# A fused attention and expert kernel: block tables split at entry 48, row loads three blocks ahead of the weight loads, one load for the tails

## What was changed

The second part of both tables begins at entry 48 instead of 41, and its loads start at entries 48, 56, 64 and 72. SyncE's loop runs three steps longer: in step i it loads the rows of block i and the weights of block i - 3, and the two tables are loaded in different steps. The eight tails are read by one load of eight values after the weights of block 29, and the eight blanks are issued two at a time after the weights of blocks 29 to 32, instead of one value load and one blank after each of the blocks 32 to 39.

```diff
+    LEAD = 3
...
+    SECOND = -(-SURE // CHUNK) * CHUNK
+    TABLE = SECOND + -(-PART_BLOCKS[1] // CHUNK) * CHUNK
...
-        expert_of = sb("expert_of", [1, BLOCKS], I32)
-        row_of = sb("row_of", [1, BLOCKS], I32)
+        expert_of = sb("expert_of", [1, TABLE], I32)
+        row_of = sb("row_of", [1, TABLE], I32)
...
+        def entry(i):
+            return i if i < PART_BLOCKS[0] else SECOND + i - PART_BLOCKS[0]
...
-                table[0:1, i:chunk(i)], engines=[engine], min_val=0, max_val=top,
+                table[0:1, entry(i):entry(i) + chunk(i) - i], engines=[engine], min_val=0, max_val=top,
...
-                def blank_tail(e):
+                def tails():
                     sp.wait_ge(tails_ok, 1)
-                    tail = sp.value_load(tail_of[0:1, e:e + 1], min_val=e * REGION, max_val=e * REGION + TOKENS)
+                    return nc.values_load_multi_w_load_instructions(
+                        tail_of[0:1, 0:E], engines=[mybir.EngineType.SP], min_val=0, ...)[1]
+
+                def blank_tail(tail):
                     sp.dma_start(sorted_dram[bass.ds(tail, P), :], blank[:, :]).then_inc(blanked, 16)
...
-                def load_block(i, expert, place_of):
+                def load_rows(i, place_of):
                     s = i % RING
                     if i >= RING:
                         sp.wait_ge(returned[s], i // RING * 16)
                     sp.dma_start(rows[s][:, :], sorted_dram[bass.ds(place_of, P), :]).then_inc(row_loaded[s], 16)
+
+                def load_w1(i, expert):
                     if i >= 4:
                         sp.wait_ge(mid_ps, 2 * i - 6)
-                    sp.dma_start(w1[s % 4][:, :], a["L0_ffn_exp_W1"][bass.ds(expert, 1)]...)
-                      .then_inc(w1_loaded[s % 4], 16)
+                    sp.dma_start(w1[i % 4][:, :], a["L0_ffn_exp_W1"][bass.ds(expert, 1)]...)
+                      .then_inc(w1_loaded[i % 4], 16)
...
-                for i in range(BLOCKS):
+                for i in range(BLOCKS + LEAD):
+                    n = i - LEAD
                     if i == 0:
                         wait_part(0)
                         sp.wait_ge(moe_loaded, (2 * E + 2) * 16)
                     if i == PART_BLOCKS[0]:
                         wait_part(1)
-                    if chunk(i):
-                        experts = table_part(mybir.EngineType.SP, expert_of, i, E - 1)
-                        places_of = table_part(mybir.EngineType.SP, row_of, i, SPARE + (GROUPS - 1) * P)
-                        at = i
-                    load_block(i, experts[i - at], places_of[i - at])
-                    if 0 <= i - (PART_BLOCKS[0] - E - 1) < E:
-                        blank_tail(i - (PART_BLOCKS[0] - E - 1))
+                    if i < BLOCKS:
+                        if chunk(i):
+                            places_of, placed = table_part(mybir.EngineType.SP, row_of, i, ...), i
+                        load_rows(i, places_of[i - placed])
+                    if n >= 0:
+                        if chunk(n):
+                            experts, at = table_part(mybir.EngineType.SP, expert_of, n, E - 1), n
+                        load_w1(n, experts[n - at])
+                    if n == 29:
+                        tail_rows = tails()
+                    if 0 <= n - 29 < E // 2:
+                        for e in range(2 * (n - 29), 2 * (n - 29) + 2):
+                            blank_tail(tail_rows[e])
...
-                    V.scalar_tensor_tensor(out=expert_of[:, SURE:BLOCKS], in0=block_e[:, 0:n], ...)
+                    V.scalar_tensor_tensor(out=expert_of[:, SECOND:SECOND + n], in0=block_e[:, 0:n], ...)
...
-                    V.scalar_tensor_tensor(out=row_of[:, SURE:BLOCKS], in0=block_i[:, 0:n], ...)
+                    V.scalar_tensor_tensor(out=row_of[:, SECOND:SECOND + n], in0=block_i[:, 0:n], ...)
```

More of the change, by code:

```diff
@@ L362, in _ @@
                     load(k % 2, k + 2)
-                def blank_tail(e):
+                def tails():
                     sp.wait_ge(tails_ok, 1)
-                    tail = sp.value_load(tail_of[0:1, e:e + 1], min_val=e * REGION, max_val=e * REGION + TOKENS)
+                    return nc.values_load_multi_w_load_instructions(
+                        tail_of[0:1, 0:E], engines=[mybir.EngineType.SP], min_val=0, max_val=(E - 1) * REGION + TOKENS,
+                        skip_runtime_bounds_check_because="an expert's count is at most TOKENS")[1]
+                def blank_tail(tail):
                     sp.dma_start(sorted_dram[bass.ds(tail, P), :], blank[:, :]).then_inc(blanked, 16)
@@ L380, in load_block @@
                     sp.dma_start(rows[s][:, :], sorted_dram[bass.ds(place_of, P), :]).then_inc(row_loaded[s], 16)
+                def load_w1(i, expert):
                     if i >= 4:
                         sp.wait_ge(mid_ps, 2 * i - 6)
-                    sp.dma_start(w1[s % 4][:, :], a["L0_ffn_exp_W1"][bass.ds(expert, 1)].rearrange("o p h -> (o p) h"))\
-                      .then_inc(w1_loaded[s % 4], 16)
+                    sp.dma_start(w1[i % 4][:, :], a["L0_ffn_exp_W1"][bass.ds(expert, 1)].rearrange("o p h -> (o p) h"))\
+                      .then_inc(w1_loaded[i % 4], 16)
                 def load_results(g):
@@ L395, in _ @@
                         wait_part(1)
-                    if chunk(i):
-                        experts = table_part(mybir.EngineType.SP, expert_of, i, E - 1)
-                        places_of = table_part(mybir.EngineType.SP, row_of, i, SPARE + (GROUPS - 1) * P)
-                        at = i
-                    load_block(i, experts[i - at], places_of[i - at])
-                    if 0 <= i - (PART_BLOCKS[0] - E - 1) < E:
-                        blank_tail(i - (PART_BLOCKS[0] - E - 1))
+                    if i < BLOCKS:
+                        if chunk(i):
+                            places_of, placed = table_part(mybir.EngineType.SP, row_of, i, SPARE + (GROUPS - 1) * P), i
+                        load_rows(i, places_of[i - placed])
[8 more added lines that the diff above has]
+                            blank_tail(tail_rows[e])
                 for s in range(RING):
@@ L1907, in second_table @@
                     dve.drain()
-                    V.scalar_tensor_tensor(out=expert_of[:, SURE:BLOCKS], in0=block_e[:, 0:n], scalar=float(2 * E - 1),
+                    V.scalar_tensor_tensor(out=expert_of[:, SECOND:SECOND + n], in0=block_e[:, 0:n], scalar=float(2 * E - 1),
                                            in1=second[:, 0:n], op0=ALU.min, op1=ALU.add)
@@ L1911, in second_table @@
                     dve.drain()
-                    V.scalar_tensor_tensor(out=row_of[:, SURE:BLOCKS], in0=block_i[:, 0:n], scalar=float(P),
+                    V.scalar_tensor_tensor(out=row_of[:, SECOND:SECOND + n], in0=block_i[:, 0:n], scalar=float(P),
                                            in1=block_r[:, 0:n], op0=ALU.mult, op1=ALU.add).then_inc(table_ok, 1)
```

## The program it belongs to

```python
x = x + xattn(layernorm(x), ctx_1024, ctx_1024, mask, ...)
x = x + attention(layernorm(layernorm(x)), Wq, Wk, Wv, Wp)   # causal, 64 tokens a sequence
logits = flat @ gate_W + gate_b                 # flat: the normalised tokens, 4096 x 128
top_v, top_i = jax.lax.top_k(logits, 2)
w = jax.nn.softmax(top_v, axis=-1)
for e in range(8):
    mid = jax.nn.gelu(flat @ exp_W1[e] + exp_b1[e], approximate=False)   # 128 -> 512
    y_e = mid @ exp_W2[e] + exp_b2[e]                                    # 512 -> 128
    out = out + w_full[:, e:e + 1] * y_e
```

## The kernel as it stood

| what | before |
|---|---|
| median of 3 runs | 573.14 us |
| profiled execution: own time / span | 570.31 / 567.4 us |
| PE busy, share of the span | 495.5 us, 87% |
| ScalarE, VectorE, GpSimd busy | 300.3, 369.4, 341.4 us |
| granted PE clock, mean | 0.966 |
| first-layer matmuls, L669 | 568, mean 285 ns |
| a block's eight matmuls of either layer on the chain, 490 to 500 us | 0.89 us |
| weight load `w1`, 79 issues | 256 KB each, 3.7 us from issue to landing |
| chain that ended last, by engine | PE 47%, DVE 17%, issue 9%, ACT 7%, SPq 5% |

### Its profile

The page is one execution under the profiler, slowest core; times in us unless marked ns, Lnnn a source line. Parts: engine busy times, 40 slices in busy tenths (PEclk is TensorE's granted clock), DMA queues, the critical chain, the costliest instruction groups (busy, mean ns, idle before and its releaser), DMA issues.

```text
span 567.4 us, 14148 instructions
## 1 busy us (share of the span) xinstructions
PE 495.5 (87%) x4446; PEld 406.0 (72%) x4446; DVE 369.4 (65%) x1162; ACT 300.3 (53%) x911; POOL 341.4 (60%) x416
## 2 busy tenths in 40 slices
PE   4887999999999999999998999899978787988890
PEld 3545767767777777777776776589967676888890
DVE  4766677787687687687587676845734453444465
ACT  3327457566477477477477265365734244444450
POOL 4837359448688688688668667425665654344441
PEclk9999899999999999999999999889997799999995
DMA  6930100101100200200000000156644455666876
GB/s 130 183 81 2 38 2 12 29 1 31 28 21 2 58 19 1 59 20 3 20 20 2 21 19 25 28 157 172 193 134 135 139 159 151 207 172 190 268 230 201
DMA packets 57851, 47.70 MB, mean 84 GB/s; under 512 B 15406, under 2 KB 44465, under 8 KB 57780
## 3 DMA queue, kind: packets, MB, share of 16 engines
q1 hardware_dynamic: 46930, 32.85, 21.9%
q0 software_dynamic: 4320, 8.47, 4.3%
q10 hardware_dynamic: 6530, 5.51, 3.1%
HBM read 35.18 MB, written 12.08 MB: 83 GB/s over the span
## 4 chain that ended last, share of the span: by engine, by line
PE 47%; DVE 17%; issue 9%; ACT 7%; SPq 5%; POOL 5%; DVEq 3%; DMA 3%; another core or an unknown queue 2%; ACTq 1%; POOLq 0%
PE bank L669 8%; PE bank L680 6%; PE bank L572 5%; PE bank L494 4%; PE bank L599 4%; ACT places L944 4%; PE bank L416 3%; PE bank L577 2%; PE bank L586 2%; DVE places L1688 2%; POOL rs L1255 2%; ACT mid L1067 2%; DVE mx L1720 2%; PE bank L487 2%
## 5 line engine op out<-in xcount | busy, mean ns | idle before, releaser
L1067 ACT ACTIVATE mid<-bank,b 128x128 f32<-128x128 f32 x284 | 81.7, 369 | 87.6 <-PE bank L669 54.8
L1411 POOL DMA_INDIRECT result_rows<-back,rows x71 | 69.5, 979 | 86.7 <-DVE back L1932 59.7
L669 PE MATMUL bank<-hT,w 128*128 128x128 f32 x568 | 81.5, 285 | 11.5 <-ACT mid L1067 8.1
L669 PEld LDWEIGHTS bank<-hT,w 128*128 128x128 f32 x568 | 72.5, 198 | 14.1 <-ACT mid L1067 7.1
L680 PE MATMUL bank<-w,mid 128*128 x568 | 78.9, 283 | 2.6 <-issue 2.6
L680 PEld LDWEIGHTS bank<-w,mid 128*128 128x128 f32 x568 | 71.6, 197 | 3.8 <-issue 3.3
L1399 POOL DMA_INDIRECT sorted_rows<-send,slot_u x64 | 64.2, 1003 | 16.3 <-issue 16.0
L1379 POOL TENSOR_TENSOR km<-kb,head 128x512 f32<-128x512 f32 x56 | 58.5, 1050 | 23.2 <-ACT kb L1004 13.3
L599 PEld LDWEIGHTS bank<-vbd,pT 128*128 128x128 f32 x512 | 64.2, 194 | 7.5 <-ACT pT L1029 4.1
L572 PE MATMUL bank<-km,qbd 128*128 128x512 f32 x128 | 67.1, 606 | 0.0
L599 PE MATMUL bank<-vbd,pT 128*128 128x36 f32 x512 | 64.8, 273 | 0.9 <-ACT pT L1029 0.9
(11 more groups left out here) (213 smaller groups left out, 986.2 us busy)
## 6 DMA issues: line engine op xcount, KB each, us to landing
w<-in_L_ffn_exp_W_dram SPq DMA_DIRECT2D x79, 256.0 KB, 3.7
rows<-sorted_rows SPq DMA_DIRECT2D x71, 65.0 KB
places<-result_rows ACTq DMA_DIRECT2D x12, 256.0 KB
places<-in_x_dram SPq DMA_DIRECT2D x8, 256.0 KB
places<-in_ctx_dram SPq DMA_DIRECT2D x8, 256.0 KB
out_dram<-acc ACTq DMA_DIRECT2D x8, 256.0 KB
result_rows<-back,rows POOLq DMA_INDIRECT x71
sorted_rows<-send,slot_u POOLq DMA_INDIRECT x64
```

The source lines that it names most:

```text
L669: last = pe.matmul(hidden[pair % 3][:, c % 2 * P:c % 2 * P + P], w1[s % 4][:, c * P:c * P + P], hT[s % 4][:, :], start=True, stop=True)
L1067: A(mid[s][:, c, :], hidden[(2 * i + c // 2) % 3][:, c % 2 * P:c % 2 * P + P], ACT.Gelu, bias=b1[:, bass.ds(expert, 1), c]).then_inc(mid_o ...
L1411: G.indirect_dma_start(out=result_dram, out_offset=bass.IndirectOffsetOnAxis(ap=rows[s][:, D:D + 1].bitcast(U32), axis=0), in_=back[i % BA ...
```

## Expected

PE was taken to set the pace in the expert blocks, about 1.9 us each. Late rows, 5 us, and table loads, 5 us, sum to 10 us, less 2 us for the weights: 565.0 us, range 559.0 to 572.0.

## Timing with the edit

The kernel after the change took 560.28 us (median of 10 runs, 553.41 to 568.82) beside 571.88 us for the kernel before (10 runs, 569.77 to 578.25), 11.6 us less. In a second comparison, on another occasion, it was 0.9796 (0.9708 to 0.9884). The kernel is faster, by 2.0 to 2.5%; both intervals reach across 2%, so on which side of 2% it lies is not settled.

What follows compares the result with a forecast made beforehand.

Steps and rivals of the forecast that it cites:

- Late rows behind SyncE: Expert blocks after about 450 us: PE waits for rows SyncE asked for late; lead and single tail load remove 5 us.
- Dear table loads: Eight-entry table loads at entries 41, 49, 57, 65: a start at 48 saves PE 1.3 us each, 5 us at most.
- the deduction: Expert blocks, once rows are early: PE meets the weights, four buffers and 3.7 us to land; 2 us taken off.
- The way to a slower kernel: SyncE's early row load waits for its ring buffer, delaying weights 0.4 us on 45 blocks: 18 us, 581 us; chance 0.04.

## Afterwards

### Why the prediction was right or wrong

It forecast 565 us, 8 us off a median of 573.14 us, and gave 0.69 to a change within 2%. Measured were 560.28 us, 11.6 us under the 571.88 us of before: the time lay inside the range of 559 to 572 us, the change came out larger than forecast and, at ratios of 0.9755 and 0.9796, near 2%, on a side that the intervals leave open.

**The main cause.** In the kernel before, SyncE asked for a block's rows behind two table loads of 1.6 to 1.7 us each, and PE then stood. The timelines of SyncE and of PE in the kernel before show it at block 41, with the two loads in the gap between the first two lines:

```profile
476.41 0.33 SPq L383 DMA_DIRECT2D w<-in_L_ffn_exp_W_dram  x1
480.72 0.33 SPq L380 DMA_DIRECT2D rows<-sorted_rows  x1
482.48 0.33 PE L659 MATMUL bank<-ident,rows 128*128 128x128 f32 x1 [2.32 <-DMA rows<-sorted_rows]
```

The rows were asked for 1.8 us before PE transposed them; with all of the change it is 9.0 us at this block. PE then has no wait for rows between 409 and 545 us (before 4.1 us in four waits, and 1.8 us more at a row transpose), SyncE's queue falls from 5% of the chain to nothing (1% in a second trace), and from 476 to 520 us PE is busy for 43.43 us (42.52 in the second trace) instead of 38.37. The other half of the cause is the engines' own table loads: they too became cheap, and PE no longer stands behind them. PE's idle stretches from 476 to 545 us, from its timelines:

| kernel | before a row transpose, us | before other matmuls, us |
|---|---|---|
| before | 4.5 | 4.5 |
| second table at entry 48 alone | 2.7 | 0.6 |
| lead and single tail load, table at entry 41 | 0 | 3.5 |
| all of the change, two traces | 0 and 0 | 0.8 and 1.8 |

Two parts of the change reach this by different ways, and either is nearly enough. With only the single tail load the ratio to before was 0.9922; the second table at entry 48 on top of it gave 0.9787, the three blocks of lead on top of it 0.9785, and both 0.9755 and 0.9796 in two comparisons. So each is worth about 1.4%, 8 us, where the other is missing (0.9787 / 0.9922 = 0.986, good to some 0.7% either way), and what it adds to the other was not resolved (0.9787 and 0.9785 without it, 0.9755 and 0.9796 with it). The lead without the single tail load was not tried.

**Late rows behind SyncE, 5 us: right in place and size.** The forecast laid them to eight tail loads and to two table loads in front of one row load. The eight tail loads, turned into one and moved forward with their blanks, are worth 4.3 us timed by themselves (571.31 against 575.61 us; 2 to 7 us by the interval), and the trace of that run still has 3.0 us of row waits. With the lead on top no row wait is left, where the kernel before had 5.9 us from 409 to 545 us, the one put down to ScalarE counted in.

**Dear table loads, 1.3 us at each of four places on PE, 5 us: the duration right, the reason for it not quite, the worth dependent on the rest.** The loads fell from 1.75 and 1.96 us to 0.56 and 0.61 us, as forecast from the loads of the first part. What makes a load cheap was read as "a start at 48"; a run with other starts had 0.60 us from entries 52, 60 and 68 and 1.9 to 2.0 us from 2, 10 and 18, so a multiple of four entries is enough. In the trace of the kernel before PE stood 0.96, 1.46, 1.20 and 0.38 us behind the four loads, 4.0 us in all, beside 5 forecast. The worth was taken as a sum of its own. With the dear loads back and the lead kept, the kernel took 561.23 us, where a separate 5 us would have made it 565: PE then stands 0.2 to 1.2 us at each of the four places, 2.6 us in all, most of it for ScalarE, whose load of 1.7 us is partly covered by the block that PE is ahead. With entry 48 alone the kernel took 563.69 us, 9.9 us less than before, more than the 5 forecast for it, because the cheap load also shortens the delay of the rows: the longest wait for them fell from 2.3 to 1.2 us. The sum of the two, 10 us, was close to the 11.6 us measured because both were read from waits that stood one after another in the same trace, 9.0 us of them from 476 to 545 us, of which 0.8 and 1.8 us are left; as prices of the two parts, each taken alone, they were wrong (9.9 us for entry 48, 12.3 us for the lead with the single tail load), since each part also shortens waits counted under the other.

**The step that failed** is the deduction, "I take off 2 us, because once the rows are early PE will meet the next limit, the weights, which still have four buffers and 3.7 us to land". That limit was not met: no wait of PE after the change names the weights, and from 476 to 520 us PE stands 0.57 us in 44 (1.48 in the second trace). The 3.7 us is also not the landing of these loads; it is the median of eight `w2` loads at 15 to 27 us, the only ones with a landing time. Counted off from the DMA packets, a block's `w1` took about 2.8 us from its issue to its last packet (4.7 at most), and in blocks 41 to 69 it was there at least 1.7 us before PE's first matmul with it, 3.3 us in the median (0.8 and 3.7 us in the second trace). The load may be issued when PE is through with the first layer four blocks earlier, and the three blocks between, 5.7 us, cover it. Without the deduction the forecast would have been 563 us from the old median, 10 us or 1.7% less; the 1.6 us that are then still missing are less than the 2.3 us by which the two comparisons of the same kernel differ (0.9755 and 0.9796).

**The way to a slower kernel did not open.** The early row load does wait for its ring buffer, 3.2 us in five waits, 1.4 us at most (3.6 us in two waits, 2.6 at most, in the second trace), and not 0.4 us at each block. The weight load behind it has the slack named above, and PE's waits show nothing of it.

**Left open.** One trace of the kernel after gains 11.2 us between blocks 24 and 69, the other 8.2 us, and most of the difference arises in blocks 24 to 28, 8.7 us against 11.8; the reason was not tried. Why a table load with a start off a multiple of four takes 1.1 to 1.4 us longer was not tried either, nor what the bounds checks and the place of the blanks have of the 4.3 us of the tails.

### What to carry to other kernels

Compare the same instruction at its other places in the trace before pricing it: one load of eight registers took 0.6 us or 1.9 us by its first entry alone, and padding a table by a few entries was worth 9.9 us by itself. When one queue issues both early and late loads, let the load that another engine needs first run ahead of the one that waits for a buffer, and keep register loads out from between them. Two measures against the same wait are not two terms of a sum: price each with the other in place, and deduct for a "next limit" only if its slack, here 3.3 us in the median, is really used up. Before using a median of the profile, see which instructions it is taken from: the 3.7 us stood beside 79 loads and came from eight others than those in question.

### What the runs showed of the hardware

A load of eight table entries into an engine's registers took 0.5 to 0.9 us from entries 0, 8, 16, 24, 48, 52, 56, 60, 64 and 68, and 1.8 to 2.1 us from entries 2, 10, 18, 26, 34, 41, 49 and 57, on ScalarE, VectorE and PE alike. SyncE had 1.5 to 1.9 us for the second kind, but two of its records from entries 26 and 34 show only 0.7 us, which stays unexplained. A load of six entries took 0.8 to 1.0 us from entry 72 or 76 and 1.3 to 1.6 us from entry 65. The Trainium skill, "SBUF — State Buffer", section "Operand start alignment", lets a 4-byte operand start at any multiple of 4 bytes and says of this rule that it "is about legality, not speed". These runs agree that such starts work, and add the price: a start off a multiple of 16 bytes from the table's first entry was three times as slow.

Behind the dear loads PE stood 0.4 to 1.5 us each in the second part of the blocks of the kernel before (0.2 to 1.2 us where the rows came early). In the first part, from block 6 to 24, they cost nothing: 48.3 us with them and without. A likely reason, argued and not tried: in the first part PE also has the attention's matmuls of the last groups between the blocks, and from 476 us on nothing but the blocks' own.
